# Attention block with a two-layer local-attention feed-forward: local context with both heads side by side, outer projection with its norm on ScalarE

**Profile.** The page is one execution under the profiler, slowest core; times in us unless marked ns, Lnnn a source line. Parts: engine busy times, 40 slices in busy tenths (PEclk is TensorE's granted clock), DMA queues, the critical chain, the costliest instruction groups (busy, mean ns, idle before and its releaser), DMA issues.

```text
span 2375.5 us, 32390 instructions; the slowest of 8 cores (2356.8 to 2375.5 us)
## 1 busy us (share of the span) xinstructions
PE 2120.9 (89%) x9936; PEld 852.7 (36%) x9936; DVE 1093.7 (46%) x1591; ACT 1158.3 (49%) x1409; POOL 731.4 (31%) x958
## 2 busy tenths in 40 slices
PE   4999999999997777778999999997777999999995
PEld 2422222222223422223444444442222344444443
DVE  3756666666636547757222222125666522222213
ACT  4489999999991237775222111014677422221100
POOL 1332222222205446651213311225664121321100
PEclk8999999999999899989999999999898999999996
DMA  8231110100026400021553455420003163545437
GB/s 212 37 54 23 25 26 14 23 14 14 18 76 159 134 9 10 6 41 25 86 89 60 79 74 78 99 36 10 10 5 54 28 103 56 89 77 79 79 60 256
DMA packets 64483, 144.17 MB, mean 61 GB/s; under 512 B 7488, under 2 KB 12096, under 8 KB 64320
## 3 DMA queue, kind: packets, MB, share of 16 engines
q0 software_dynamic: 45376, 84.95, 24.1%
q1 hardware_dynamic: 18944, 57.14, 8.0%
HBM read 201.83 MB, written 16.78 MB: 92 GB/s over the span
## 4 chain that ended last, share of the span: by engine, by line
PE 70%; DMA 9%; DVE 7%; issue 6%; ACT 6%; POOL 1%; DVEq 0%; SPq 0%; ACTq 0%; POOLq 0%
PE SC L1604 23%; PE CX L689 8%; PE CX L1695 6%; PE FL L575 6%; PE FL L1695 6%; PE SC L675 6%; PE FL L1008 3%; DMA x1s<-xt 3%; ACT E L728 2%; PE SC L972 2%; PE SC L512 2%; DMA out<-xr 2%; DMA wqk<-wq_t 2%; PE FL L1243 1%; DVE u L1035 1%
## 5 line engine op out<-in xcount | busy, mean ns | idle before, releaser
L1604 PE MATMUL SC<-hn,w 128*128 128x512 bf16 x2752 | 599.5, 380 | 8.9 <-DMA w<-w1g_t 4.8
L728 ACT ACTIVATE E<-SC,negB 128x1024 bf16<-128x1024 f32 x512 | 543.8, 1122 | 37.6 <-PE SC L675 32.8
L1604 PEld LDWEIGHTS SC<-hn,w 128*128 128x128 bf16 x2752 | 269.4, 98 | 337.1 <-issue 15.7
L1631 DVE SCALAR_TENSOR_TENSOR h<-SC,params,gg 128x512 bf16<-128x512 f32 (+1 forms) x176 | 132.1, 750 | 459.9 <-ACT gg L1615 450.4
L1615 ACT ACTIVATE gg<-SC,params 128x512 bf16<-128x512 f32 x168 | 115.3, 687 | 432.5 <-PE SC L1604 432.5
L689 PE MATMUL CX<-E,va 128*128 128x512 bf16 x1024 | 303.6, 381 | 1.7 <-DVE CB L753 0.9
L675 PE MATMUL SC<-qT,kT 64*128 64x512 bf16 x1024 | 200.7, 387 | 6.1 <-ACT E L728 2.0
L575 PE MATMUL FL<-hT,wqk 128*128 128x512 bf16 x512 | 182.0, 394 | 15.1 <-DMA wqk<-wq_t 15.1
L611 POOL TENSOR_TENSOR sq<-qraw 128x512 bf16<-128x512 bf16 x64 | 66.5, 1038 | 342.9 <-DVE qraw L586 342.9
L1695 PE MATMUL CX<-h,w 128*128 128x512 bf16 x704 | 156.4, 382 | 2.6 <-DMA w<-w_t 2.6
L1695 PE MATMUL FL<-h,w 128*128 128x512 bf16 x704 | 154.6, 379 | 0.0
(11 more groups left out here) (152 smaller groups left out, 2661.8 us busy)
## 6 DMA issues: line engine op xcount, KB each, us to landing
w<-w_t POOLq DMA_DIRECT2D x64, 352.0 KB, 5.7
w<-w1a_t POOLq DMA_DIRECT2D x84, 256.0 KB, 4.9
w<-w1g_t POOLq DMA_DIRECT2D x84, 256.0 KB, 4.4
ctxT<-x SPq DMA_DIRECT2D x16, 512.0 KB, 13.0
xt<-x SPq DMA_DIRECT2D x16, 512.0 KB, 4.7
x1s<-xt SPq DMA_DIRECT2D x16, 512.0 KB, 5.5
xr<-x1s SPq DMA_DIRECT2D x16, 512.0 KB, 5.6
out<-xr SPq DMA_DIRECT2D x16, 512.0 KB, 6.3
```

Source lines behind the costliest of these rows:

```text
L728: e.activation(E[n % 4], SC[n % 2], AF.Exp, bias=negB[:, g % 2:g % 2 + 1], scale=0.125).then_inc(*ex.up(g, n))
L1604: m = e.matmul(ps, w1[w1_slot(ms, k)][:, c * 128:(c + 1) * 128], hn[:, c, hf * 512:(hf + 1) * 512], start=c == 0, stop=c == 7)
L1631: e.scalar_tensor_tensor(h2[r, u, hf * 512:(hf + 1) * 512], SC[0][r, b], b1a_sb[r, l, u:u + 1], gg[n % 2][r, :], ALU.add, ALU.mult).then_i ...
```

**Old kernel.**

- time, median of 3 runs: 2376.49 us (2375.62 to 2380.6)
- profiled execution: its time, its span: 2377.05 us, 2375.5 us
- busy in the span: PE 2120.9 us, DVE 1093.7, ACT 1158.3, POOL 731.4
- chain that ended last: PE 70%, DMA 9%, DVE 7%, issue 6%, ACT 6%, POOL 1%
- outer projection, 729 to 817 us: PE busy 69.53 of 88.00 us, granted clock 0.91
- first local attention, 885 to 1034 us: PE busy 110.36 of 149.00 us, DVE 104.73, ACT 108.67, POOL 99.12, clock 0.94
- second local attention, 1640 to 1792 us: PE busy 115.43 of 152.00 us, DVE 103.24, ACT 108.70, POOL 98.98, clock 0.90

**Reference program.**

```
x = x + attn(layernorm(x))       # 16 heads of 64, full attention, 3D rotary, + bo
x = x + ffn(layernorm(x))        # ffn returns x after two such layers:
  def _layer(x, ...):            # DEPTH = 2
    q, k, v = split(shift_token(x) @ wqkv)         # 8 heads of 64
    q = l2norm(q) * qs ; k = l2norm(k) * ksc
    q, k = rotary_xpos(q, k)
    # window of 512: a query sees keys of its own block and of the block before,
    # masked to 0 <= i - j <= 512
    o = softmax(q k^T * 8, masked) @ v
    x = x + o @ wo
    h = layernorm(shift_token(x)) * lg + lb
    a, g = split(h @ w1 + b1)
    x = x + (a * gelu(g)) @ w2 + b2
```

**Change tried.** In local attention the product of a part is made by four matmuls in place of two. Two of them, with 64 columns of v each, write the contexts of both heads into partitions 0 to 63 and 64 to 127 of one bank; two with a tile of ones write the softmax sums likewise into the other bank. The reciprocal and the scaling then each take one instruction for both heads, and the memset of ones beside v goes. The copies out of PSUM of slices 1 and 3 move one unit on, and stand behind the sine product on VectorE. In the outer projection, SyncE loads four tiles of x again during the last pair of heads, and GpSimd adds the bias to them there. The norm of a row tile moves from VectorE to ScalarE, with a second buffer that lies over CA and CB. VectorE negates the mean as it does in the first norm.

```diff
--- before.py
+++ after.py
@@ -271,6 +272,9 @@
         ctxT = SB("ctxT", [128, DC, N], BF16, outer)
         wvo = SB("wvo", [128, DC, 1024], BF16, outer)
         h0 = SB("h0", [128, 1024], F32, outer)
+        fourth = contextlib.ExitStack()
+        h0s = [h0, SB("h0b", [128, 1024], F32, fourth)]
+        fourth.close()
         CA = SB("CA", [128, 512], F32, outer); CB = SB("CB", [128, 512], F32, outer)
         lden = SB("lden", [128, 512], F32, outer); rden = SB("rden", [128, 512], F32, outer)
         h1 = [h0.bitcast(BF16)[:, i * 1024:(i + 1) * 1024] for i in range(2)]
@@ -408,20 +412,25 @@
                            src[:, i * 512:(i + 1) * 512]).then_inc(*bst.up(ph, t, i))
             e.wait_ge(*bst.at(ph, t, 1))
             e.bn_aggr(bnm[:, t % 2, :], bns[:, t % 2, :]).then_inc(*bst.up(ph, t))
-            if ph == 0:
-                e.wait_ge(*bst.at(ph, t))
-                e.tensor_scalar(nmean[:, t % 2:t % 2 + 1], bnm[:, t % 2, 0:1], -1.0, None, ALU.mult,
-                                ALU.bypass).then_inc(*bst.up(ph, t, "neg"))
+            e.wait_ge(*bst.at(ph, t))
+            e.tensor_scalar(nmean[:, t % 2:t % 2 + 1], bnm[:, t % 2, 0:1], -1.0, None, ALU.mult,
+                            ALU.bypass).then_inc(*bst.up(ph, t, "neg"))
 
         def act_row_rstd(e, ph, t):
             e.wait_ge(*bst.at(ph, t))
             e.activation(lnv[:, t % 2:t % 2 + 1], bnm[:, t % 2, 1:2], AF.Ln,
                          bias=eps5).then_inc(*rlv.up(ph, t))
             e.wait_ge(*rlv.at(ph, t))
-            e.activation(rstd[:, t % 2:t % 2 + 1], lnv[:, t % 2:t % 2 + 1], AF.Exp,
-                         scale=-0.5).then_inc(*rrs.up(ph, t))
+            i = t % 2
+            e.activation(rstd[:, i:i + 1], lnv[:, i:i + 1], AF.Exp, scale=-0.5).then_inc(*rrs.up(ph, t))
+            e.wait_ge(*bst.at(ph, t, "neg"))
+            e.wait_ge(*rrs.at(ph, t))
+            e.activation(nmr[:, i:i + 1], rstd[:, i:i + 1], AF.Identity,
+                         scale=nmean[:, i:i + 1]).then_inc(*rrs.up(ph, t, "mean"))
+            e.wait_ge(*rrs.at(ph, t, "mean"))
 
         def dve_ln1(e):
+            e.memset(ones, 1.0).then_inc(*ini.up("ones"))
             e.memset(eps5, 1e-5).then_inc(*ini.up("eps5"))
             e.memset(eps18, 1e-18).then_inc(*ini.up("eps18"))
             e.memset(ln125, float(np.log(0.125))).then_inc(*ini.up("ln125"))
...
@@ -822,18 +826,25 @@
                 for s in range(4):
                     sp_den(e, g, s)
                     if g == 7 and s == 0:
-                        for t in range(3):
-                            sp_x_again(e, t)
                         e.wait_ge(*qk_out.at(7, 7))
                         e.wait_ge(*qk_nrm.at(7, 7))
+                        for t in range(4):
+                            sp_x_again(e, t)
                         sp_tables(e, 0)
             for t in range(NT):
-                if t + 3 < NT:
+                if 4 <= t + 3 < NT:
                     sp_x_again(e, t + 3)
                 e.wait_ge(*x1.at(t, 1))
                 e.dma_start(x1s_d[t * 128:(t + 1) * 128, :], XT[t % 4]).then_inc(*x1_st[t % 4].up(t, by=16))
 
+        def pool_x_bo(e, t):
+            e.wait_ge(*xo_ld[t % 4].at(t))
+            e.tensor_tensor(XT[t % 4], XT[t % 4], b_rep, ALU.add).then_inc(*xbo.up(t))
+
         def pool_oproj(e):
+            e.wait_ge(*bor.at("bo"))
+            for t in range(4):
+                pool_x_bo(e, t)
 
             e.wait_ge(*cx_mm.at(7, 3))
             e.memset(xfT[:, :, 0:1], 0.0).then_inc(*col0.up("xf"))
@@ -842,11 +853,9 @@
             e.wait_ge(*cx_out.at(7, 3, 1))
             for h in range(3):
                 pool_wqi(e, 0, h)
-            e.wait_ge(*bor.at("bo"))
-            for t in range(NT + 3):
-                if t < NT:
-                    e.wait_ge(*xo_ld[t % 4].at(t))
-                    e.tensor_tensor(XT[t % 4], XT[t % 4], b_rep, ALU.add).then_inc(*xbo.up(t))
+            for t in range(1, NT + 3):
+                if 4 <= t < NT:
+                    pool_x_bo(e, t)
                 if t >= 3:
                     e.wait_ge(*xf_ev.at(t - 3, 1))
                     n = 1 + (t - 3) * 128
@@ -874,32 +883,31 @@
                         e.wait_ge(*cx_ev.at(7, 3, 1))
                     for c in range(DC):
                         m = e.transpose((CX, FL)[t % 2][:, c * 128:(c + 1) * 128],
-                                        h0[:, c * 128:(c + 1) * 128], idf)
+                                        h0s[t % 2][:, c * 128:(c + 1) * 128], idf)
                     m.then_inc(*h0_tp.up(t - 2))
 
         def dve_oproj(e):
-            for t in range(NT + 1):
-                if t < NT:
-                    e.wait_ge(*xbo.at(t))
-                    for h in range(2):
-                        e.wait_ge(*wo_mm.at(t, h))
-                        sl = slice(h * 512, (h + 1) * 512)
-                        e.tensor_tensor(XT[t % 4][:, sl], SC[t % 2][:, sl], XT[t % 4][:, sl],
-                                        ALU.add).then_inc(*x1.up(t, h))
-                    e.wait_ge(*x1.at(t, 1))
-                    dve_row_stats(e, 1, t, XT[t % 4])
-                if t >= 1:
-                    e.wait_ge(*rrs.at(1, t - 1))
-                    if t >= 2:
-                        e.wait_ge(*h0_tp.at(t - 2))
-                    e.tensor_scalar(h0, XT[(t - 1) % 4], bnm[:, (t - 1) % 2, 0:1],
-                                    rstd[:, (t - 1) % 2:(t - 1) % 2 + 1], ALU.subtract,
-                                    ALU.mult).then_inc(*h0_rdy.up(t - 1))
+            for t in range(NT):
+                e.wait_ge(*xbo.at(t))
+                for h in range(2):
+                    e.wait_ge(*wo_mm.at(t, h))
+                    sl = slice(h * 512, (h + 1) * 512)
+                    e.tensor_tensor(XT[t % 4][:, sl], SC[t % 2][:, sl], XT[t % 4][:, sl],
+                                    ALU.add).then_inc(*x1.up(t, h))
+                e.wait_ge(*x1.at(t, 1))
+                dve_row_stats(e, 1, t, XT[t % 4])
 
         def act_oproj(e):
             for t in range(NT + 2):
                 if t < NT:
+                    i = t % 2
                     act_row_rstd(e, 1, t)
+                    if t == 1:
+                        e.wait_ge(*cx_out.at(7, 3, 1))
+                    if t >= 2:
+                        e.wait_ge(*h0_tp.at(t - 2))
+                    e.activation(h0s[i], XT[t % 4], AF.Identity, bias=nmr[:, i:i + 1],
+                                 scale=rstd[:, i:i + 1]).then_inc(*h0_rdy.up(t))
                 if t >= 2:
                     e.wait_ge(*h0_tp.at(t - 2))
                     for i in range(2):
...
@@ -947,13 +954,6 @@
             e.wait_ge(*si_mm.at(l, 53))
             for p in range(4):
                 e.dma_start(woi[:, p, :], dw["wo_i"][l, p]).then_inc(*woi_ld.up(l, by=16))
-
-        def pool_vi_ones(e, l):
-            if l == 0:
-                e.wait_ge(*wo_mm.at(NT - 1, 1))
-            else:
-                e.wait_ge(*w2_mm.at(l - 1, 1, 7))
-            e.memset(vi[:, :, :, 1, :], 1.0).then_inc(*vi_one.up(l))
 
         def pe_vi(e, l, t):
             if l == 0:
@@ -1181,14 +1181,15 @@
             e.wait_ge(*msk.at(l, M))
             if m == FIRST_UNIT[s] and (p or s):
                 e.wait_ge(*ci_ev.at(*(l, p, s - 1) if s else (l, p - 1, 3)))
-            if M == 0:
-                e.wait_ge(*vi_one.at(l))
+
             for k, (kc, q0, n, col, w) in enumerate(parts):
+                first, final = m == FIRST_UNIT[s], m == LAST_UNIT[s] and k == len(parts) - 1
                 for h in range(2):
-                    i = e.matmul(CX[:, h * 512 + q0:h * 512 + q0 + n], vi[:, p, kc, h:h + 2, :].rearrange("p a d -> p (a d)"),
-                                 exps(M)[:, h, col:col + n],
-                                 start=m == FIRST_UNIT[s],
-                                 stop=m == LAST_UNIT[s] and k == len(parts) - 1)
+                    e.matmul(CX[64 * h:64 * h + 64, q0:q0 + n], vi[:, p, kc, 2 * h, :],
+                             exps(M)[:, h, col:col + n], start=first, stop=final)
+                for h in range(2):
+                    i = e.matmul(CX[64 * h:64 * h + 64, 512 + q0:512 + q0 + n], ones,
+                                 exps(M)[:, h, col:col + n], start=first, stop=final)
             if m == LAST_UNIT[s]:
                 i.then_inc(*ci_mm.up(l, p, s))
 
@@ -1207,23 +1208,20 @@
             e.wait_ge(*ci_ev.at(l, p, s))
             if before:
                 e.wait_ge(*ci_out.at(*before, 1))
-            CAi, CBi, rdi = ctx_bufs(p)
-            e.activation(rdi[0:64, :], CAi[64:128, :], AF.Ln).then_inc(*di_l.up(l, p, s, 0))
-            e.activation(rdi[64:128, :], CBi[0:64, :], AF.Ln).then_inc(*di_l.up(l, p, s, 1))
-            e.wait_ge(*di_l.at(l, p, s, 1))
+            _, CBi, rdi = ctx_bufs(p)
+            e.activation(rdi, CBi, AF.Ln).then_inc(*di_l.up(l, p, s))
+            e.wait_ge(*di_l.at(l, p, s))
```

(36 more changed lines are left out.)

**After the run.** New time over old: 0.9878, so faster.

The changed kernel takes 2349.73 us (median of four runs, 2346.34 to 2418.3), the kernel before 2377.11 us (2375.62 to 2380.6); the ratio is 0.9878, with a 95% interval of 0.9859 to 0.9897. Ratios leave disturbed executions out, which the medians still contain.

What follows compares the result with a forecast made beforehand. The prediction held the local attentions bound by no engine but by short waits in a ring of TensorE, VectorE, ScalarE and GpSimd. Its terms, 6.5 + 25 - 6 = 25.5 us saved, gave 2351 us, range 2332 to 2370.

Steps and rivals of the forecast that it cites:

- The fewer instructions: Local attention: dropping one of each pair of scalings and half the logarithms saves 5 us a layer, half of 11 us.
- The copies behind the sine: Local attention: context copies placed after VectorE's sine product save about 1 us at five or six places, 5 us a layer.
- The memset of ones: Local attention: removing the 3.55 us memset that the first masks wait for saves 2.5 us a layer.
- The matmuls on halves of the columns: Local attention: four matmuls a part overlap in pairs; twice as many weight loads cost about 3 us a layer, 6 in all.
- the strongest way to a slower kernel: Local attention: column-half pairs run serially, adding some 46 us matmul time a layer; kernel near 2390 us; slower by over 0.2%: 0.10.
- The outer projection: Outer projection: sums of x and bias made during the last slice, plus the norm moved to ScalarE, save 6.5 us together.
- the earlier start: Outer projection: VectorE's first add and the store chain behind it start about 4.5 us earlier.
- the norm on ScalarE: Outer projection: moving the norm off VectorE with two buffers gives only about 2 us, at the last tile.

**Why the prediction was right in sum, and where its terms were not.**

The prediction said 2351 us, 25.5 us saved; 2349.73 us were measured, 27.4 us saved. In what follows, "idle" and "busy" are TensorE's, in the two local attentions together, as means of the eight cores. The two stages fell from 380.4 to 354.7 us in sum. "The sine" is VectorE's product with the sine table, for which a norm matmul of TensorE waits.

**The main cause** is that a slice of local attention now needs one logarithm and one scaling for both heads instead of two each, which takes instructions off ScalarE and VectorE, for whose results TensorE waits. With logarithm, scaling and memset put back and all else as changed, the kernel lost 17 us of the 27 (ratio 0.9951 with an interval of 0.9934 to 0.9968, against 0.9878). Its local attentions got 17.8 us longer: 11.6 us are idle time, and 6.2 us are busy time of the same matmuls at a lower granted clock. With the copies and scalings put back into their old places instead, ahead of the sine, the changed kernel kept its gain within what could be measured (2355.4 us, ratio 0.9885, interval 0.9842 to 0.9927), and its local attentions lost 6.0 of the 25.7 us gained. The new order alone, put into the kernel before, gave less than half (ratio 0.9946). In the trace the two parts show in different waits. The wait for the sine tells of the order, in the first of the two local attentions: 30.2 us before, 13.9 us with the order alone, 11.9 us after, and still 12.3 us with the instructions put back. The instructions show in TensorE's wait for ScalarE's first step of the norm of q and k, which stands in one order with the logarithms: 4.8 us with them put back and none after, both local attentions together, and in smaller shares of the waits for VectorE.

**The clock, which the prediction left out.** In local attention 62.1 us of TensorE's work ran at 1.2 GHz before and 43.8 us after. As a matmul takes about twice as long there (steps of 427 against 216 ns), that is an estimated 9 us of the 25.7 us gained. In the same way the new products cost some 10 us of busy time, and idle time fell by 26.7 us. Whether the shorter waits brought the better clock isn't shown.

**The fewer instructions: right in kind, somewhat too small.** The prediction gave the scalings and logarithms 10 us for both layers, half of the removed VectorE time, and the memset 5 us. Put back together the three cost 17.8 us beside the new order; without the new order, the two local attentions got 19.7 us shorter with these changes, after paying for the new matmuls. Halving the logarithm alone again cost 5.1 us, 5.7 of idle time; halving the scaling alone cost 5.8 us, 3.8 of idle time. The idle time nearly adds up (9.5 us against 11.6 us for both with the memset); the rest of the difference to 17.8 us is the clock.

**The copies behind the sine: 10 us foretold, and it depends.** From a wait of 1.67 us the prediction reckoned 1 us at five or six places a layer. Alone, in the kernel before, the new places took 12.2 and 13.6 us from the first three pairs of heads, and cost 5.9 and 5.1 us in the last pair. Beside the fewer instructions they took 6.8 us a layer and cost 3.3 and 4.3 us. In sum that is 14.9 us alone and 6.0 us beside the fewer instructions. The idle time that the order saves is the same in both, 8.1 and 8.5 us; the difference is busy time, 6.8 us less in the one case and 2.5 us more in the other, and so the clock. What the prediction missed altogether is the last pair. It has no sine to get ahead of, but adds of the inner projection stand before the copies there, and the next context product waits for the copies (2.14 us at one place after, and 5.6 us in two waits of the first layer, where there was 1.6 us before).

**The memset of ones: its 5 us don't show.** It took 3.55 us of GpSimd, the first masks waited for it, and the prediction gave its absence 2.5 us a layer. The exps of the first twelve units start within 0.3 us of where they did, relative to the first exp, and the first exp itself comes 64.6 us behind the first product of v in either kernel. The context product that reads the masks stands three units of scores and projections later in TensorE's order, and shows no wait there in either trace. The step that failed is from "something waits for it" to "the end waits for it". By itself the memset was not put back; at most the 2.1 us of idle time that the two halvings leave open could be its share.

**The matmuls on halves of the columns: right about the overlap, and near in the price.** It was foretold from the score matmuls on halves of the rows that such pairs overlap, at a cost of 6 us in all for the weight loads. A pair of 512 columns takes 0.41 us together, a single matmul of the old kind 0.38 us and two of them 0.59 us. In otherwise equal local attentions the halves cost 7.0 us: 14.0 us more busy time, an estimated 4 of them by the clock, and 7.0 us less idle time. Which share of the busy time is weight loads wasn't measured. So the strongest way to a slower kernel, pairs that run one after the other, didn't happen. The Trainium skill, page "TensorEngine Tiling (Array Packing)", section "When to Use Tiling", gives twofold column tiling for 64 columns of weights; this case's trace agrees, with the 0.41 us of the pair.

**The outer projection: right in the start, too large in the norm.** 4.5 us were foretold for the earlier start, and 2 us for the norm on ScalarE. In the mean of the cores the first store came 4.6 us sooner behind the last copy. From there to the last store it took 1.1 us longer (80.1 against 79.0 us), and from that to the first product of v 0.5 us less, so the stage got 4.0 us shorter. The norm with its two buffers gave nothing that shows, though no run put it back alone.

The sum came out right in part by luck. The instructions brought more than their term and the memset next to nothing; the last pair lost some 4 us a layer beside the fewer instructions, which nobody had counted; and the clock gave an estimated 9 us that stand in no term.

**What to carry to other kernels.**

Before you call two changes more or less than the sum of their parts, split the stage into the busiest engine's busy and idle time and look at the granted clock. Here reordering seemed to be worth 14.9 us alone and 6.0 us beside the fewer instructions, and two halved instructions seemed to cost more together than one by one; in TensorE's idle time the parts nearly add up, and the rest was the same matmuls at another clock. Equal busy time is no proof either that new matmuls are free: a better clock hid some 9 us of them. A wait that gets shorter beside a change need not be the one that this change removed; the run with the change taken back tells. A step in the lag between two traces that sits at a moved instruction tells of that place and not of the stage: the new order alone gave the whole step of 2.9 us at the first exp behind the first moved copy, 2.0 us of it were gone one exp later, and the last pair gave 6 us back. When an instruction is moved behind another to free a wait, look at the passes of the loop where the other isn't there, and at what stands in front of it in its place.

**What wasn't expected of the hardware.**

A scaling of 128 partitions took 708 ns in the mean, about as much as one of 64 partitions (689 ns), so two heads side by side cost VectorE half. TensorE's granted clock differed between kernels that differ by a few instructions on other engines, and stayed with the kernel: the mean over the cores was 0.968 to 0.971 in four executions with the copies early and the scalings late, and 0.962 to 0.963 in six with the removed instructions put back. A weight load of 64 columns took 106 to 110 ns in the median, against 98 ns for one of 128 columns: it is no shorter. But the two loads of a pair took 0.11 us together, and with 448 loads more their busy time over the whole kernel didn't grow (852.7 us before, 847.1 us after).
